# A perceiver layer on one core: fourteen split value tiles per group of heads, and an unsplit last output projection

**Profiler page.** How to read it: one execution, slowest core, us unless ns; L and a number is a source line. 1 busy time by engine, 2 the same in 40 slices (tenths; PEclk the granted TensorE clock), 3 DMA queues, 4 the chain that set the end, 5 groups by cost and what they waited for, 6 DMA issues and landing times.

```text
span 653.9 us, 11646 instructions
## 1 busy us (share of the span) xinstructions
PE 631.9 (97%) x3771; PEld 521.9 (80%) x3771; DVE 451.3 (69%) x998; ACT 430.9 (66%) x925; POOL 422.3 (65%) x392
## 2 busy tenths in 40 slices
PE   7898899999999999999999999999999999999986
PEld 7887778888897888888888888888766798888853
DVE  4544687786768677866867685778768689656633
ACT  4665478656956784876578567847753589777650
POOL 0661079739846983787398379838945269987860
PEclk9999999999999999999999999999999999999999
DMA  9511002102010210111020101101093586476100
GB/s 302 186 57 43 1 1 98 65 2 74 23 66 1 98 66 0 48 52 65 2 86 12 65 2 66 65 1 66 3 379 165 209 316 246 154 259 254 63 0 17
DMA packets 14588, 60.09 MB, mean 92 GB/s; under 512 B 2112, under 2 KB 6976, under 8 KB 8640
## 3 DMA queue, kind: packets, MB, share of 16 engines
q1 hardware_dynamic: 14528, 59.34, 24.7%
HBM read 59.07 MB, written 0.26 MB: 91 GB/s over the span
## 4 chain that ended last, share of the span: by engine, by line
PE 80%; DVE 8%; ACT 5%; issue 3%; POOL 2%; DMA 1%; SPq 0%; DVEq 0%; ACTq 0%
PE bank L1329 18%; PE bank L1331 17%; PE bank L1330 17%; PE bank L1438 11%; PE bank L1550 4%; PE bank L1600 3%; DVE cacc L1244 2%; PE bank L1391 2%; DVE top L1054 2%; PE bank L1663 1%; PE bank L1452 1%; PE bank L1336 1%; DMA pe_in<-in_ctx_t 1%; DVE pe_in L1070 1%; ACT cacc L915 1%
## 5 line engine op out<-in xcount | busy, mean ns | idle before, releaser
L609 POOL TENSOR_TENSOR xn<-xn,pe_in 128x512 f32<-128x512 f32 x114 | 153.6, 1347 | 8.6 <-ACT pe_in L789 3.9
L1329 PE MATMUL bank<-wkv_hi,kv_hi 128*128 128x256 f32 x544 | 155.2, 285 | 3.1 <-DVE junk L1027 3.0
L783 ACT ACTIVATE pe_in<-bank,k_rs 128x512 f32<-128x512 f32 x136 | 93.2, 685 | 92.6 <-DVE top L1054 76.1
L1331 PE MATMUL bank<-wkv_hi,kv_lo 128*128 128x256 f32 x544 | 153.7, 283 | 0.0
L1330 PE MATMUL bank<-wkv_lo,kv_hi 128*128 128x256 f32 x544 | 153.5, 282 | 0.0
L1329 PEld LDWEIGHTS bank<-wkv_hi,kv_hi 128*128 128x128 f32 x544 | 103.2, 190 | 8.3 <-DVE junk L1027 3.7
L1054 DVE SCALAR_TENSOR_TENSOR top<-bank,k_rs,top 128x512 f32<-128x512 f32 x128 | 95.5, 746 | 19.0 <-PE bank L1331 16.9
L569 POOL TENSOR_TENSOR wx_lo<-wx_raw,wx_hi 128x512 fp32r<-128x512 f32 x60 | 80.5, 1342 | 41.5 <-ACT wx_hi L728 40.9
L1330 PEld LDWEIGHTS bank<-wkv_lo,kv_hi 128*128 128x128 f32 x544 | 103.3, 190 | 4.8
L1331 PEld LDWEIGHTS bank<-wkv_hi,kv_lo 128*128 128x128 f32 x544 | 103.3, 190 | 0.0
L789 ACT ACTIVATE pe_in<-pe_in 128x512 f32<-128x512 f32 x136 | 85.8, 634 | 20.3 <-DVE pe_in L1070 20.3
(11 more groups left out here) (191 smaller groups left out, 1290.2 us busy)
## 6 DMA issues: line engine op xcount, KB each, us to landing
w_in<-in_w_xbc SPq DMA_DIRECT2D x12, 1024.0 KB, 7.7
wx_raw<-in_wq SPq DMA_DIRECT2D x8, 1024.0 KB, 4.8
wx_raw<-in_wo SPq DMA_DIRECT2D x8, 1024.0 KB, 4.8
w_in<-in_w_gate SPq DMA_DIRECT2D x8, 1024.0 KB, 5.0
w_in<-in_w_out SPq DMA_DIRECT2D x8, 1024.0 KB, 6.0
wkv_raw<-in_wkv SPq DMA_DIRECT2D x8, 512.0 KB, 3.4
pe_in<-in_ctx_t SPq DMA_DIRECT2D x7, 512.0 KB, 9.0
gate<-in_norm_w SPq DMA_DIRECT2D x1, 2048.0 KB, 7.1
```

The lines of the kernel that those rows point to most:

```text
L609: nc.gpsimd.tensor_tensor(xn[:, :], before, pe_in[:, j, :], ALU.add).then_inc(sum_ok, 1)
L783: nc.scalar.activation(pe_in[:, j, :], score_bank(n)[:, :], ACT.Copy, scale=k_rs[g % 2][:, j:j + 1])\
L1329: nc.tensor.matmul(dst, a_hi, b_hi, start=start, stop=False)
L1331: return nc.tensor.matmul(dst, a_lo, b_hi, start=False, stop=stop)
```

**Timings so far.**

- median of 3 runs: 655.52 us (654.48 to 655.66)
- the profiled execution: 655.67 us, span 653.9 us, granted clock 0.997
- busy, share of the span: TensorE 97%, VectorE 69%, ScalarE 66%, GpSimd 65%
- chain that ended last: TensorE 80%, VectorE 8%, ScalarE 5%, GpSimd 2%
- 486.0 to 500.3 us, last group's value products: TensorE busy 14.30 of 14.30 us
- 500.3 to 505.3 us: TensorE busy 4.56 of 5.00 us, granted clock 1.00
- 505.3 to 509.1 us, last group's output products: TensorE busy 3.80 of 3.80 us, granted clock 0.55
- 600 to 620 us, state-space stage: TensorE 20.00, VectorE 12.42, ScalarE 13.79, GpSimd 14.93 of 20 us
- 620 to 636 us: TensorE 13.81, VectorE 6.59, ScalarE 8.80, GpSimd 11.93 of 16 us

**Reference program.**

```python
x = x + xattn(layernorm(x), ctx_4096, Wq, Wk, Wv, Wo, q_norm_w, k_norm_w)   # 32 query heads, 8 key/value heads
x = x + mamba(layernorm(x), in_proj_w, conv_weight, ..., out_proj_w)        # 64 heads of 64, 8 groups, 128 steps
x = x + ffn(layernorm(x), weight, bias, lora_A, lora_B, starts)

# xattn: kv = concatenate(context (2048 rows), latents (128 rows)) -> 2176 rows
q = rms_norm((latents @ Wq) per head, q_norm_w);  k = rms_norm((kv @ Wk) per head, k_norm_w);  v = kv @ Wv
probs = softmax(q k^T / sqrt(128));  out = (probs @ v) @ Wo
# ffn: y = x @ weight.T + bias + (x @ A.T) @ B.T   with the adapter A, B picked by the starts
```

**Patch.**

- Tiles 3 to 16 of a group are split, where it was eight tiles (`SPLIT_TILES`). By the rule `splits` that is 89 products instead of 51 (12 in group 0, 14 in each of groups 1 to 5, 7 in group 6, none in group 7). The pass with the lower exponentials goes first and releases their one buffer (`e_lo_used`). `o_hi` and `o_lo` share the buffers of `e_hi[0]` and `e_lo`.
- In the last group the output of the value products is copied once (`last_o`) and multiplied with unsplit fp32 output weights, straight from `wx_raw`. Its two kinds of sums stand before and after its first output product and are added on VectorE. The sums of group 6 move behind its first output product.
- The matmuls on the identity (`keep_clock`) at the end of groups 6 and 7 are gone.
- The low-rank rows have another buffer and are masked by GpSimd at the start of the last group. The linear weights are loaded once into `lw` by a load of their own, the low-rank part is added from the bank by VectorE; ScalarE's copies and GpSimd's additions are gone. The upper and lower parts of the linear weights are made one step of the state-space loop earlier (`t == MG - 2`).

```diff
-SPLIT_TILES = (3, 5, 7, 9, 11, 13, 15, 16)
-VALUE_SLOTS, SPLIT_SLOTS = 26, 14
+SPLIT_TILES = tuple(range(3, TILES))
+VALUE_SLOTS, SPLIT_SLOTS = 24, 22
...
-        o_hi = asb("o_hi", [P, SW], F32R)
-        o_lo = asb("o_lo", [P, SW], F32R)
+        o_hi, o_lo = e_hi[0], e_lo
...
-            BIG += [("linear", 0)] if t == MG - 2 else []
...
-            own = {4: 2, 8: 3, 9: 4}
+            own = {4: 2, 8: 3, 10: 4}
...
-            return (g + 1, (6, 7, 10, 11).index(j)) if j in (6, 7, 10, 11) else None
+            return (g, j - 1) if 1 <= j < 5 else None
...
             for m in range(8):
                 load_big(m)
+            sp.wait_ge(pv_done, (GROUPS - 1) * TILES + 2)
+            sp.wait_ge(sum_ok, (GROUPS - 1) * SUMS + 1)
+            sp.dma_start(lw[:, :, :], ffn_w).then_inc(lw_in, 16)
...
+            def lora_rows():
+                pool.wait_ge(lora_in, 32)
+                pool.wait_ge(lmask_ok, 1)
+                nc.gpsimd.tensor_tensor(lora_b_rows[0:AR, :], lora_b_rows[0:AR, :], lmask[:, 0:1].broadcast_to([AR, DM]), ALU.mult)\
+                    .then_inc(lb_ok, 1)
...
                 if t == MG - 2:
-                    linear_weights()
-                if t == MG - 1:
                     linear_lo()
...
-                        hi_part(o_hi[:, :], out_bank[:, :], o_hi_ok)
+                        if more:
+                            hi_part(o_hi[:, :], out_bank[:, :], o_hi_ok)
+                        else:
+                            nc.scalar.activation(last_o, out_bank[:, :], ACT.Copy).then_inc(o_hi_ok, 1)
...
-            for c in range(DC - 1):
-                lora_out(c)
...
-                if t == MG - 1:
+                if t == MG - 2:
                     act.wait_ge(blk_done, blocks_to("gate", MG - 2))
+                    act.wait_ge(lw_ok, DC)
                     for k in range(DC):
-                        act.wait_ge(lw_ok, k + 1)
                         hi_part(wg_hi[0][:, k, :], lw[:, k, :], wg_hi_ok)
...
                 dve.wait_ge(e_hi_ok, k)
                 if k > 1:
-                    dve.wait_ge(pv_done, split_tile(k - 1) + 1)
+                    dve.wait_ge(e_lo_used, k - 1)
+                if g and split_tile(k - 1) // TILES < g:
+                    dve.wait_ge(wo_done, HPG * g)
                 lo_part(e_lo[:, :], pe_in[:, j, :], e_hi[k % 2][:, :], e_lo_ok)
...
+                if g == GROUPS - 1:
+                    dve.wait_ge(res_ok, 1 + HPG * g)
+                    link(nc.vector.tensor_copy(inv_sum[:, :], sums_bank(g)[:, 0:HPG]))
+                    link(nc.vector.tensor_tensor(inv_sum[:, :], inv_sum[:, :], sums_bank(g)[:, HPG:2 * HPG], ALU.add))
+                    nc.vector.reciprocal(inv_sum[:, :], inv_sum[:, :]).then_inc(inv_ok, 1)
+                else:
+                    nc.vector.reciprocal(inv_sum[:, :], sums_bank(g)[:, 0:HPG]).then_inc(inv_ok, 1)
...
+            def linear_weights(c):
+                dve.wait_ge(lora_done, c + 1)
+                dve.wait_ge(lw_in, 16)
+                nc.vector.tensor_tensor(lw[:, c, :], lw[:, c, :], lora_bank(c)[:, :], ALU.add).then_inc(lw_ok, 1)
+
+            for c in range(DC - 1):
+                linear_weights(c)
...
-                    last = split_product(out_bank[:, :], v_hi[:, v, :], v_lo[:, v, :], e_hi[k % 2][:, :], e_lo[:, :],
-                                         j == 0, j == TILES - 1)
+                    nc.tensor.matmul(out_bank[:, :], v_hi[:, v, :], e_lo[:, :], start=j == 0, stop=False).then_inc(e_lo_used, 1)
+                    nc.tensor.matmul(out_bank[:, :], v_hi[:, v, :], e_hi[k % 2][:, :], start=False, stop=False)
+                    last = nc.tensor.matmul(out_bank[:, :], v_lo[:, v, :], e_hi[k % 2][:, :], start=False, stop=j == TILES - 1)
...
+            def other_sums(g):
+                pe.wait_ge(sum2_ok, TILES - 2 - POOL_SUMS_LAST)
+                for h in range(HPG):
+                    last = nc.tensor.matmul(sums_bank(g)[:, HPG + h:HPG + h + 1], top[:, h * P:(h + 1) * P], one1[:, :],
+                                            start=True, stop=True)
                 last.then_inc(sums_done, 1)
...
-                split_product(wo_bank(g, h)[:, :], o_hi[:, s], o_lo[:, s], w_hi[:, h, :], w_lo[:, h, :], True, True)\
-                    .then_inc(wo_done, 1)
+                if g < GROUPS - 1:
+                    last = split_product(wo_bank(g, h)[:, :], o_hi[:, s], o_lo[:, s], wx_hi[:, h, :], wx_lo[:, h, :], True, True)
+                else:
+                    last = nc.tensor.matmul(wo_bank(g, h)[:, :], last_o[:, s], wx_raw[:, h, :], start=True, stop=True)
+                last.then_inc(wo_done, 1)
...
-                        if j == TILES - 1:
-                            if g == GROUPS - 2:
-                                pe.wait_ge(k_ms_ok, GROUPS * TILES)
-                                keep_clock(8, bank[3])
-                            if g == GROUPS - 1:
-                                keep_clock(9, key_bank)
+                        if j == TILES - 1 and g < GROUPS - 2:
                             row_sums(g)
...
-                if g == GROUPS - 2:
-                    keep_clock(5, bank[3])
                 if more:
                     tops_transposed(g + 1)
...
                 if g == GROUPS - 2:
                     projected(g, 0)
+                    row_sums(g)
...
+                if g == GROUPS - 1:
+                    row_sums(g)
                 if g >= 0 and g != GROUPS - 2:
                     projected(g, 0)
+                if g == GROUPS - 1:
+                    other_sums(g)
```

More of the change, by code:

```diff
@@ L140, in perceiver_program @@
         w_in = [sb(f"w_in{n}", [P, DC, BLK]) for n in range(8)]
+        lw = sb("lw", [P, DC, DM])
         xnt = sb("xnt", [P, DC, Q])
@@ L209, in perceiver_program @@
         e_lo_ok = sem("e_lo_ok")
+        e_lo_used = sem("e_lo_used")
         k_rs_ok = sem("k_rs_ok")
@@ L279, in perceiver_program @@
         lora_done = sem("lora_done")
-        lw_out = sem("lw_out")
+        lw_in = sem("lw_in")
         lw_ok = sem("lw_ok")
@@ L310, in wo_bank, with sums_bank @@
             return (key_bank, small_bank)[h % 2]
-        sums_bank = shift_bank[:, 0:HPG]
-        lora_a_rows, lora_b_rows = wx_raw[:, 0, :], wx_raw[:, 1, :]
+        def sums_bank(g):
+            return (bank[4] if g == GROUPS - 2 else shift_bank)[:, 0:2 * HPG]
+        half_weights = "p c k -> p (c k)"
+        lora_a_rows, lora_b_rows = wkv_raw[:, 0:2, :].rearrange(half_weights), wkv_raw[:, 2:4, :].rearrange(half_weights)
+        last_o = q_tmp[:, :, :].rearrange("p h d -> p (h d)")
         def lora_bank(c):
@@ L508, in _ @@
                     load(wx_raw, wq[g + 3], wx_in)
-            sp.wait_ge(wo_ok, GROUPS)
+            sp.wait_ge(wkv_ok, GROUPS)
             sp.dma_start(lora_a_rows, lora_a).then_inc(lora_in, 16)
@@ L515, in _ @@
             sources = {"bc": lambda k: w_xbc[MG + k], "x": lambda k: w_xbc[k], "gate": lambda k: w_gate[k],
-                       "out": lambda k: w_out[k], "linear": lambda k: ffn_w}
+                       "out": lambda k: w_out[k]}
             def load_big(m):
@@ L568, in lo_quarter @@
                 pool.wait_ge(hi_ok, p * 4 + k + 1)
-                part = nc.gpsimd.tensor_tensor(lo[:, k, :], wx_raw[:, k, :], hi[:, k, :], ALU.subtract)
+                part = nc.gpsimd.tensor_tensor(lo, wx_raw[:, k, :], hi, ALU.subtract)
                 if k == 3:
@@ L612, in _ @@
             for k in range(4):
-                lo_quarter(wq_hi_ok, 0, k, wx_hi, wx_lo, wq_ok)
+                lo_quarter(wq_hi_ok, 0, k, wx_hi[:, k, :], wx_lo[:, k, :], wq_ok)
             key_roots(0)
@@ L620, in _ @@
             for k in range(4):
-                lo_quarter(wq_hi_ok, 1, k, wx_hi, wx_lo, wq_ok)
+                lo_quarter(wq_hi_ok, 1, k, wx_hi[:, k, :], wx_lo[:, k, :], wq_ok)
             for B in (3, 4):
                 key_roots(B)
+            def lora_rows():
[3 more added lines that the diff above has]
+                    .then_inc(lb_ok, 1)
             def group(g):
                 more, more2 = g + 1 < GROUPS, g + 2 < GROUPS
+                if not more:
+                    lora_rows()
                 for j in range(TILES):
-                    if more and g >= 0 and j in (0, 5, 9, 10):
-                        key_roots((g + 1) * KT_BATCHES + {0: 1, 5: 2, 9: 3, 10: 4}[j])
+                    if more and g >= 0 and j in (0, 5, 9, 11):
+                        key_roots((g + 1) * KT_BATCHES + {0: 1, 5: 2, 9: 3, 11: 4}[j])
                     if more2 and j == 15:
@@ L634, in group @@
                     if more2 and g >= 0 and j in WQ_STEPS:
-                        lo_quarter(wq_hi_ok, g + 2, WQ_STEPS.index(j), wx_hi, wx_lo, wq_ok)
+                        k = WQ_STEPS.index(j)
+                        lo_quarter(wq_hi_ok, g + 2, k, wx_hi[:, k, :], wx_lo[:, k, :], wq_ok)
                     if more2 and g >= 0 and j in (5, 6):
@@ L691, in gate_lo @@
                         .then_inc(wg_lo_ok, 1)
```

(65 more changed lines are left out.)

36 lines of the change are left out of this document (9 added, 27 removed).

**Estimate beforehand.** The prediction took TensorE to set the pace in the groups of heads. Splits 6, stalls -2, seam fill 2, end of last group 3 and linear weights 4 sum to 13 us less, so 642.5 us, range 636 to 650.

**After the run.** Run time went down by 1.2%.

The changed kernel took 646.95 us (646.56 to 648.95, 4 runs) against 655.5 us; the ratio is 0.9882, 95% interval 0.9864 to 0.99. So it is faster by 6 to 8.5 us, about 1%, where 13 us were forecast. The profiled execution of the first four was the slowest of them (648.95 us).

The account below looks back on a forecast made before the run.

Parts of the forecast that it names:

- The 38 added split products: Groups of heads: 38 more split products save about 0.16 us each, about 6 us, less 2 us set aside for stalls.
- The rival: Groups: one buffer for lower exponentials, VectorE near full; TensorE waits 0.7 us per added tile, 27 us, about 667 us; slower 0.04.
- Fill (matmuls on the identity) at the seam before the last group: Seam before the last group: removing fill of 1.78 and 1.11 us on the chain saves 2 us.
- End of the last group: Last value product to low-rank products: fill gone, four unsplit products replace twelve passes; 3 us less of 8.8 us.
- The linear weights' parts a step earlier: Late state-space stage: GpSimd's lower parts, 5.00 us on the chain, move a step earlier and weight assembly goes; 4 us less.

**Why the direction was right and the gain smaller than forecast.**

The change made the kernel faster, 646.95 us against 655.5, where 642.5 was forecast, within the range of 636 to 650. The main cause of the gain is not the fourteen split tiles. It is the removal of work that stood on TensorE's chain at three seams, and a move of one step. In the traces of before and after the span fell by 6.73 us. Both hold a stretch at half of TensorE's clock at the end of the attention; a second trace of the changed kernel without it spans 1.7 us less there and 8.8 us less than before in all, so about 1.7 us of the 8.5 by the medians may be the clock and not the edit. The four parts that the prediction priced brought 0.46 + 1.95 + 0.84 + 2.23 = 5.5 us, which alone would have given 650.0 us, the edge of the range. That the time lay well inside is in part luck: a move that it did not price and the clock helped. By parts:

- **The 38 added split products: 0.46 us, forecast 4** (6 gross, 2 set aside for stalls). This is the term that failed. The changed kernel with the old eight split tiles took 648.87 us, against 648.51 us with fourteen in the same comparison. The price was right: between the kernel with eight split tiles and the one with all but tile 10 split, groups 1 to 5 got shorter by 4.01 us for 25 products, 0.160 us each. What was missed is that one tile of the fourteen loses more than it saves. Tile 10 follows the one step without a projection of keys and values, and the lower exponentials have one buffer. VectorE can start them only when TensorE's pass over those of tile 9 frees it, 0.58 us after that pass began, and then takes 1.31 us beside a subtraction on GpSimd; TensorE gets there in about 1.4 us and waits. With tile 10 alone left plain the kernel took 644.47 us, 4.0 us less (3.3 us in the traces), and TensorE's idle time for the lower part fell from 2.1 to 0.3 us. In the traces tile 10 costs 0.57 us in each of the groups 1 to 5.
- **It takes both, the one buffer and GpSimd.** When tiles 4, 6 and 8 of group 1 were left plain, GpSimd's subtraction began 0.65 us earlier against that pass in this group. The lower part of tile 10 then took 0.69 us, and TensorE did not wait for it, though the tile was split and the buffer the only one. The group lasted 58.99 us instead of 59.15, with three plain products that cost 0.16 us each. No run gave the lower exponentials a second buffer or moved GpSimd's operation alone, so what either would bring is not shown.
- **The rival was the right mechanism in a small place.** It was that VectorE would be late with the lower exponentials for want of a buffer, with 0.7 us for each added tile. It happens at one tile of a group and not at all fourteen, since the other steps are longer. VectorE's load as a whole, 56.58 of 66 us, does not cost time: with tile 10 plain it was 55.92 of 66 us and in groups 1 to 5 every other tile brought its full 0.16 us.
- **The prologue (from the first scores to group 0) and group 0 gave time back, which the sum left out (both are in the 0.46 us).** During the first scores VectorE and ScalarE set the pace, and the values of tiles 4, 6 and 8 of group 1 are split there: with these three plain it took 0.51 us less. In group 0 the added splits cost 0.73 us (57.60 against 56.87 us), 0.43 of it at tile 10, where TensorE waited 0.86 us. With tile 10 plain group 0 was still 0.30 us longer for four more split tiles, where 0.64 us less was due. Most of that stands at tile 11: TensorE waited 0.27 us for its lower part, and steps 10 and 11 took 3.84 and 3.05 us, where they took 3.34 and 2.82 in the later groups. The last 0.2 us are open.
- **A part that the prediction did not price: 1.65 us.** The transposes of the last key tile moved from step 9 to step 10, and GpSimd's work for them from step 10 to step 11. In step 9 they stood right behind the scores, and the scores' third pass took 0.52 us to the next instruction instead of 0.23. With both put back in the kernel with eight split tiles, a group lasted 59.66 us again, as before, instead of 59.31; the prologue took 0.81 us less.
- **Fill (matmuls on the identity) at the seam before the last group: forecast 2 us, right.** With the eight split tiles and the step for the transposes as before, group 6 took 47.17 us without the fill and with the sums moved, 49.12 before, 1.95 us less. With the fill put back in the changed kernel 1.83 us came back. Of its 2.89 us on the chain (16 records of 1.78 us and the ten of the line below) the rest had hidden a wait for the running maximum, of 0.84 us in the changed kernel. Before:

```profile
480.24 1.11 PE bank L1336 x10
```

- **End of the last group: forecast 3 us, measured 0.84.** The value products took 0.30 us more, and from the last of them to the low-rank products it took 8.11 us instead of 9.25, both with the stretch at half the clock. The removal of the fill is enough to explain that: with it back, this stretch grew by 1.25 us. So the rest, the unsplit products among it, brought nothing in sum; they were not put back by themselves, and why is read from the traces. TensorE waits for GpSimd's sums, which end 0.5 us after the value products are through (the prediction counted none); two sets of sums take 1.05 and 0.79 us on the chain, where one of 0.8 was counted, and the line below shows that both, 16 records, had taken 1.92 us before; and a plain product of 0.86 us costs more than the three passes of 0.23 that it replaces.

```profile
502.77 1.92 PE bank L1452 x16
```

- **The linear weights' parts a step earlier: forecast 4 us, measured 2.23.** Direction and place were right: with the parts back in the last step the stretch from the last block of x to the end took 40.08 us, and 37.91 in the changed kernel. The 5.00 us on the chain were not all to be had, as TensorE's own products (1.73 and 3.49 us) then stood there. The four additions on VectorE cost nothing that shows: from the low-rank products to the last block of x both kernels took 104.82 us.

The parts add up to 0.46 + 1.65 + 1.95 + 0.84 + 2.23 = 7.13 us; the start and the small differences of group lengths between profiles are the 0.4 us that are left to 6.73.

**What to carry to other kernels.**

Where a producer and a consumer share a single buffer, find the shortest step between two uses: free, start and write must fit into that step, not into the average one. Take for the write the time that it has beside what runs at that moment: here 0.58 + 0.69 us fitted into 1.4 us and 0.58 + 1.31 us, beside GpSimd, did not. One exception in a list of fourteen was worth 3.3 us in the traces, nearly as much as the other added splits brought together (3.7 us). Price a piece on the chain by what stands behind it, not by its length: fills of 2.89 and 2.01 us and a wait of 5.00 us were worth 1.83, 1.25 and 2.2 us. And read a diff for moves of a single step in the order of the work: such a line brought 1.65 us here, and 38 changed products 0.46.

**What the runs showed of the hardware.**

- The lower part of the exponentials, VectorE's subtraction of two SBUF operands of 128 x 512, took 0.68 us alone and up to 1.79 us beside GpSimd's operations on SBUF. The two that started at 230.14 and at 235.60 us of the span ended 0.54 and 0.55 us after the GpSimd operation that had started before them. The second case:

```profile
235.54 1.29 POOL L604 TENSOR_TENSOR xn<-xn,pe_in 128x512 f32<-128x512 f32 x1
235.60 1.78 DVE L998 TENSOR_TENSOR e_lo<-pe_in,e_hi 128x512 fp32r<-128x512 f32 x1
236.80 1.73 POOL L564 TENSOR_TENSOR wx_lo<-wx_raw,wx_hi 128x512 fp32r<-128x512 f32 x1
```

  GpSimd's next one then took 1.73 us instead of 1.30. A small GpSimd operation of 128 x 4, 0.20 us at the median before the change, took 0.69 us when it began 0.07 us after VectorE's subtraction of 0.69 us. The Trainium skill, page "SBUF — State Buffer", section "Who interferes with whom", states that a VectorE instruction with two SBUF inputs contends with a GpSimd instruction that reads SBUF; this trace agrees. With more operations of this kind GpSimd was slower too: its sums took 1444 ns on average after, 1347 before.
- A stretch of 3.41 us at half of TensorE's clock (1.2 instead of 2.4 GHz) falls into different places of nearly the same program, twice in one profile and not at all before the end in others. In the last group it cost 1.70 us (8.11 against 6.41). In the changed kernel TensorE had been busy for 4.70 of 5.20 us before the clock fell; in the run in which it did not fall it was busy for 5.91 of 6.41 us of the same work. The runs don't show what decides it, nor whether the fill changes its chance: with the fill back it did not come before the end either.
